# Two graph layers: TensorE takes attention steps in rounds of three instead of two

**Profile.** How to read it: one execution, slowest core, us unless ns; L and a number is a source line. 1 busy time by engine, 2 the same in 40 slices (tenths; PEclk the granted TensorE clock), 3 DMA queues, 4 the chain that set the end, 5 groups by cost and what they waited for, 6 DMA issues and landing times.

```text
span 2863.6 us, 43284 instructions
## 1 busy us (share of the span) xinstructions
PE 2801.0 (98%) x16695; PEld 1030.0 (36%) x16711; DVE 1995.6 (70%) x2296; ACT 1723.9 (60%) x1679; POOL 1749.2 (61%) x796
## 2 busy tenths in 40 slices
PE   8789999999999899999999999999999999999999
PEld 4334444444444233333333333333333333333333
DVE  7896555534443677777777767877776776787776
ACT  2430000002222788878878878887887887888786
POOL 0200000001222789888979978988897997898797
PEclk9899999999999999999999999999999999999999
DMA  7329998850001100100100010010010001001000
GB/s 224 108 77 294 257 271 274 251 185 34 30 33 45 45 5 18 35 19 8 41 26 5 27 45 4 12 41 19 8 42 26 5 27 41 8 12 37 27 1 23
DMA packets 156046, 192.69 MB, mean 67 GB/s; under 512 B 90704, under 2 KB 107088, under 8 KB 154832
## 3 DMA queue, kind: packets, MB, share of 16 engines
q1 hardware_dynamic: 88272, 173.30, 17.9%
q10 hardware_dynamic: 67584, 16.79, 4.9%
HBM read 127.14 MB, written 46.14 MB: 61 GB/s over the span
## 4 chain that ended last, share of the span: by engine, by line
PE 72%; POOL 15%; DVE 6%; issue 4%; ACT 2%; DMA 1%; SPq 0%; DVEq 0%; POOLq 0%; ACTq 0%
PE bank L1382 21%; PE score L1346 17%; POOL work L532 15%; PE score L1209 14%; PE score L1312 6%; PE score L1360 4%; PE score L1298 3%; PE score L1366 3%; DVE work L1114 2%; ACT score L715 1%; PE score L1193 1%; PE bank L1391 1%; DMA work<-work 1%; DVE nodes L892 1%; DVE wide L896 1%
## 5 line engine op out<-in xcount | busy, mean ns | idle before, releaser
L532 POOL TENSOR_TENSOR work<-work 128x1024 f32<-128x1024 f32 x672 | 1584.1, 2357 | 186.6 <-DVE work L1114 103.1
L715 ACT ACTIVATE score<-score,small 128x1024 f32<-128x1024 f32 x1024 | 1183.0, 1175 | 308.3 <-PE score L1346 307.9
L1114 DVE TENSOR_TENSOR work<-score,wide 128x1024 f32<-128x1024 f32 x736 | 884.1, 1220 | 201.7 <-ACT score L715 172.8
L1346 PE MATMUL score<-wide 64*128 64x512 f16 x6144 | 762.5, 379 | 8.2 <-DVE work L1114 5.9
L1382 PE MATMUL bank<-work,nodes 128*64 128x512 f32 x2944 | 731.9, 601 | 0.0
L1346 PEld LDWEIGHTS score<-wide 64*128 64x128 f16 x6144 | 253.2, 94 | 678.8 <-issue 254.4
L1209 PE MATMUL score<-wide,work 128*128 128x512 f16 x2048 | 471.1, 378 | 14.4 <-DVE wide L896 13.4
L516 POOL TENSOR_TENSOR wide<-wide 128x512 bf16 (+1 forms) x64 | 66.5, 1039 | 683.1 <-ACT wide L671 683.1
L1064 DVE SCALAR_TENSOR_TENSOR work<-score,work 128x1024 f32<-128x1024 f32 x256 | 313.5, 1225 | 210.0 <-ACT score L715 209.0
L714 ACT ACTIVATE wide<-score,small 128x1024 f32<-128x1024 f32 x288 | 347.2, 1205 | 35.6 <-PE score L1360 31.5
L1382 PE MATMUL bank<-wide,nodes 128*64 128x512 f32 x1152 | 295.6, 592 | 0.0
(11 more groups left out here) (132 smaller groups left out, 1557.4 us busy)
## 6 DMA issues: line engine op xcount, KB each, us to landing
work<-in_adj_dram SPq DMA_DIRECT2D x128, 512.0 KB, 6.9
adjt_dram<-work SPq DMA_DIRECT2D x32, 512.0 KB, 5.4
wide<-adjt_dram SPq DMA_DIRECT2D x32, 512.0 KB, 3.4
nodes<-in_x_dram SPq DMA_DIRECT2D x8, 1024.0 KB, 12.2
work<-in_x_dram SPq DMA_DIRECT2D x32, 256.0 KB, 4.5
x_dram<-nodes SPq DMA_DIRECT2D x32, 256.0 KB, 4.4
q_dram<-wide SPq DMA_DIRECT2D x32, 256.0 KB, 2.0
wide<-q_dram SPq DMA_DIRECT2D x32, 256.0 KB, 2.5
```

The source lines that it names most:

```text
L532: nc.gpsimd.tensor_tensor(pool_sum, pool_sum, prob[:, shared_place(k) % PB, :, :], ALU.add).then_inc(pool_added, 1)
L715: nc.scalar.activation(sc, sc, ACT.Exp, bias=neg_shift, scale=alpha).then_inc(s_exp, 1)
L1114: nc.vector.tensor_tensor(prob[:, place % PB, :, :].rearrange("p h (t n) -> p h t n", t=TB), score[at % SB][:, :, :].rearrange("p h (t n) ...
L1346: last = nc.tensor.matmul(score[buf][:, e, :], keys[rows, ks, r, kt * P:(kt + 1) * P], qs[r][rows, s, :], start=n == 0, stop=n == 2 and kt ...
```

**Starting point.**

| what | before |
|---|---|
| time, median of three runs | 2873.25 us |
| the profiled execution's own time, and its span | 2865.43 us, 2863.6 us |
| busy: TensorE, VectorE, ScalarE, GpSimd | 98%, 70%, 60%, 61% |
| attention phase (first and last start of the scores, L1346) | 933 to 2842 us |
| GpSimd add (L532), mean of one, count | 2.357 us, 672 |
| VectorE mask (L1114) and own add (L1064), mean of one | 1.220 us, 1.225 us |
| ScalarE exp (L715), mean of one; flip of a mask (L699) | 1.175 us, 0.62 us |

**Task.**

```python
h = relu(layernorm(x))
keys, queries, values = h @ Wks, h @ Wqs, h @ Wvs      # 8 heads of 64
atts = queries @ keys.T / 8
atts = atts - 1e16 * (1 - adj)                          # adj: 0/1 edges, with self loops
atts = softmax(atts)
x = x + einsum(atts, values, Wo)
```

**Change tried.** TOGETHER goes from 2 to 3. The own tiles no longer stand at fixed steps: steps in the last place of a round are chosen (9 for each pair, close to the numbers in OWN), the own tiles are dealt to them and the shared tiles to the others, so that tile(k) is the key tile of step k. OWN, the places of the output matmuls and SUM_UP are other numbers; the waits of the mask loads follow the new order. The number of steps, of own tiles, of score buffers (SB = 3), of product buffers (PB = 4) stays.

```diff
-OWN = (5, 9, 11, 15, 17, 19, 25, 29, 31)
+OWN = (6, 9, 12, 14, 17, 20, 22, 25, 30)
...
-        JOIN, SUM_UP, INVERT, DIVIDE, HIGH, LOW = 1, 3, (6, 8, 10, 13), 14, 16, 17
-        after = {20: 0, 22: 1, 26: 2, 28: 3}
+        JOIN, SUM_UP, INVERT, DIVIDE, HIGH, LOW = 1, 2, (6, 8, 10, 13), 14, 16, 17
+        after = {20: 0, 23: 1, 26: 2, 29: 3}
...
-        TOGETHER = 2
+        TOGETHER = 3
         assert len(ring) % SB == 0 and len(ring) % TOGETHER == 0
-        assert all(at % TOGETHER == 1 for at, (kind, k) in enumerate(ring) if kind == "scores" and k % NT in OWN)
+        lasts = [k for at, (kind, k) in enumerate(ring) if kind == "scores" and at % TOGETHER == TOGETHER - 1 and k % NT > SUM_UP + 2]
+        order = []
+        for r in range(PAIRS):
+            taken = min(combinations([k for k in lasts if k // NT == r], len(OWN)),
+                        key=lambda c: (max(abs(k - r * NT - kt) for k, kt in zip(c, OWN)), sum(abs(k - r * NT - kt) for k, kt in zip(c, OWN))))
+            own_tiles, shared_tiles = list(OWN), list(SHARED)
+            order += [own_tiles.pop(0) if k in taken else shared_tiles.pop(0) for k in range(r * NT, (r + 1) * NT)]
+        def tile(k):
+            return order[k]
+        own_steps = [k for k in range(STEPS) if tile(k) in OWN]
+        shared_steps = [k for k in range(STEPS) if tile(k) not in OWN]
+        chunk_from = [min(k for k in range(NT) if tile(k) // KC == c) for c in range(CH)]
+        chunk_upto = [max(k for k in range(STEPS) if tile(k) // KC <= c) + 1 for c in range(CH)]
...
-                    if k + LEAD in OWN:
-                        flip(qb, k + LEAD)
+                    if k + LEAD < NT and tile(k + LEAD) in OWN:
+                        flip(qb, tile(k + LEAD))
...
-                    if ring[at + 1][0] == "scores" and ring[at + 1][1] % NT in OWN:
-                        block_out(qb, ring[at + 1][1], (at + 1) % SB)
+                    kind, k = ring[at + TOGETHER - 1]
+                    if kind == "scores" and k in own_steps:
+                        block_out(qb, k, (at + TOGETHER - 1) % SB)
                     for a in range(at - TOGETHER, at):
                         gather(qb, first, a)
```

More of the change, by code:

```diff
@@ L24 @@
 from contextlib import ExitStack
+from itertools import combinations
 F32 = mybir.dt.float32
@@ L245, in graph_layers @@
         POOL_ADDS = len(SHARED) - 1
[L247 to L261, removed]
+        assert len(SHARED) * PAIRS % PB == 0 and len(OWN) * PAIRS % OB == 0
         LEAD = 4
-        JOIN, SUM_UP, INVERT, DIVIDE, HIGH, LOW = 1, 3, (6, 8, 10, 13), 14, 16, 17
-        after = {20: 0, 22: 1, 26: 2, 28: 3}
+        JOIN, SUM_UP, INVERT, DIVIDE, HIGH, LOW = 1, 2, (6, 8, 10, 13), 14, 16, 17
+        after = {20: 0, 23: 1, 26: 2, 29: 3}
         ring = []
@@ L272, in graph_layers, with shared_place, own_place, shared_step @@
                 ring.append(("output", after[k]))
-        TOGETHER = 2
+        TOGETHER = 3
         assert len(ring) % SB == 0 and len(ring) % TOGETHER == 0
-        assert all(at % TOGETHER == 1 for at, (kind, k) in enumerate(ring) if kind == "scores" and k % NT in OWN)
+        lasts = [k for at, (kind, k) in enumerate(ring) if kind == "scores" and at % TOGETHER == TOGETHER - 1 and k % NT > SUM_UP + 2]
[11 more added lines that the diff above has]
+        chunk_upto = [max(k for k in range(STEPS) if tile(k) // KC <= c) + 1 for c in range(CH)]
+        def shared_place(k):
+            return shared_steps.index(k)
+        def own_place(k):
+            return own_steps.index(k)
+        def shared_step(place):
+            return place // len(shared_steps) * STEPS + shared_steps[place % len(shared_steps)]
+        def own_step(place):
+            return place // len(own_steps) * STEPS + own_steps[place % len(own_steps)]
         def projected(g, idx, s):
@@ L406, in load_mask @@
             def load_mask(qb, c):
-                sp.wait_ge(p_masked, STEPS * qb + STEPS - NT + KC * (c + 1))
+                sp.wait_ge(p_masked, STEPS * qb + chunk_upto[c])
                 settled(sp)
@@ L523, in _ @@
                     for n in range(1, len(SHARED)):
-                        k = r * NT + SHARED[n]
+                        k = shared_steps[r * len(SHARED) + n]
                         pool.wait_ge(p_masked, STEPS * (qb + 1) + k + 1)
@@ L704, in exps @@
                         continue
-                    if k + LEAD in OWN:
-                        flip(qb, k + LEAD)
+                    if k + LEAD < NT and tile(k + LEAD) in OWN:
+                        flip(qb, tile(k + LEAD))
                     act.wait_ge(s_ready, STEPS * (qb + 1) + k + 1)
                     sc = score[at % SB][:, :, :]
-                    if k % NT in OWN:
+                    if k in own_steps:
                         place = own_place(k)
-                        used = own_tile(place - OB)
+                        used = own_step(place - OB)
                         if place >= OB or not first:
@@ L1058, in add_own @@
                 pair = PAIRS * qb + k // NT
-                if k % NT == OWN[0]:
+                if own_place(k) % len(OWN) == 0:
                     dve.wait_ge(den_done, pair + 1)
@@ L1062, in add_own @@
                 else:
-                    dve.wait_ge(p_masked, STEPS * (qb + 1) + own_tile(own_place(k) - 1) + 1)
+                    dve.wait_ge(p_masked, STEPS * (qb + 1) + own_step(own_place(k) - 1) + 1)
                     nc.vector.scalar_tensor_tensor(out=own_sum, in0=sc, scalar=float(EDGE_BYTE), in1=own_sum,
@@ L1067, in join @@
             def join(qb, r):
-                dve.wait_ge(p_masked, STEPS * (qb + 1) + NT * r + OWN[-1] + 1)
+                dve.wait_ge(p_masked, STEPS * (qb + 1) + own_steps[(r + 1) * len(OWN) - 1] + 1)
                 dve.wait_ge(pool_added, POOL_ADDS * (PAIRS * qb + r + 2))
@@ L1102, in masks @@
                     r, kt = k // NT, k % NT
-                    if r == 0 and kt % KC == 0:
-                        dve.wait_ge(mask_in[kt // KC], 16 * (qb + 1))
+                    if k in chunk_from:
+                        dve.wait_ge(mask_in[chunk_from.index(k)], 16 * (qb + 1))
                     dve.wait_ge(s_exp, STEPS * qb + k + 1)
-                    if kt in OWN:
+                    if k in own_steps:
                         add_own(qb, k, score[at % SB][:, :, :])
@@ L1109, in masks @@
                         place = shared_place(k)
-                        used = shared_tile(place - PB)
+                        used = shared_step(place - PB)
                         if place >= PB or not first:
                             dve.wait_ge(pv_done, PB + STEPS * qb + used + 1)
-                        dve.wait_ge(pool_added, POOL_ADDS * (PAIRS * qb + used // NT + 1) + max(SHARED.index(used % NT), 1))
+                        dve.wait_ge(pool_added, POOL_ADDS * (PAIRS * qb + used // NT + 1) + max(shared_place(used % STEPS) % len(SHARED), 1))
                         nc.vector.tensor_tensor(prob[:, place % PB, :, :].rearrange("p h (t n) -> p h t n", t=TB),
                                                 score[at % SB][:, :, :].rearrange("p h (t n) -> p h t n", t=TB),
-                                                mask[:, :, kt // 2, :, kt % 2].unsqueeze(1).broadcast_to([P, 2, TB, P]), ALU.mult).then_inc(p_masked, 1)
+                                                mask[:, :, tile(k) // 2, :, tile(k) % 2].unsqueeze(1).broadcast_to([P, 2, TB, P]), ALU.mult).then_inc(p_masked, 1)
                     if r or not first:
@@ L1339, in scores @@
             def scores(qb, k, buf):
-                r, kt = k // NT, k % NT
-                if kt == 0:
+                r, kt = k // NT, tile(k)
+                if k % NT == 0:
                     pe.wait_ge(q_in[r], 16 * (qb + 1))
@@ L1383, in values @@
                                             nodes[:, kt, (2 * r + e) * HD:(2 * r + e + 1) * HD],
-                                            p[:, e, :], start=kt == 0, stop=kt == NT - 1)
+                                            p[:, e, :], start=k % NT == 0, stop=k % NT == NT - 1)
                 last.then_inc(pv_done, 1)
@@ L1445, in _ @@
             for at in range(-TOGETHER, 0):
-                values(NB - 1, ring[at][1])
+                gather(NB, False, at)
             def output_last(r, pairs):
```

**Forecast.** The prediction took TensorE to bound the attention phase; 49 us of saved turns, mostly eaten by GpSimd's pace, late score buffers and the join, summed to about -3 us: 2870 us, no change, range 2848 to 2893.

**Effect.** Change in run time: +2.0%.

The changed kernel takes 2932.34 us (median of four runs, 2928.00 to 2933.78); the kernel before, beside it, 2874.24 us. The ratio is 1.0199, 95% interval 1.0186 to 1.0213: about 58 us slower.

What follows compares the result with a forecast made beforehand.

Steps and rivals of the forecast that it cites:

- The saving of fewer turns: TensorE in attention: each turn from scores to values and back costs about 0.28 us; rounds of three save 49 us overall.
- GpSimd's pace: Pairs of heads without output matmuls already run at GpSimd's add rate, so each gains at most 0.7 us, not 1.5.
- The chain of exponentials and add: Masked rounds: four exponentials and an add free the third score buffer late, about 0.1 us per tile; mask flips cost more.
- the join at a pair's start blocks VectorE and adds 0 to 1 us: At each pair's start, VectorE's joining of the two denominator sums was to hold it up, costing 0 to 1 us.
- three short pairs end 0 to 0.7 us ahead, the first pair about even or 1 us behind: Net per query block: the three pairs without output matmuls gain 0 to 0.7 us; the first loses up to 1 us.
- The other side: Slower case: exponentials and add stall TensorE 0.2 us more per masked round, losing some 20 us, 2892 us; slower given 0.35.

**Why the prediction was wrong.**

The time came out at 2932 us where no change, 2870 us, and at most 2893 us was forecast.

**The cause.** The kernel got slower because in rounds of three all three score buffers are filled at once, and the work of ScalarE and VectorE that frees them stands in fixed queues that no longer fit between one round and the next. It happens in two places. At the starts of the 32 pairs, ScalarE's copy of the finished pair's values and then VectorE's join of the denominators stand ahead of the exp and the mask of step 2 (the pair's third, counted from 0): with the copy one step later and the join left out the kernel took 2887.2 us, 45 us less (with the copy alone later 2910.8, with the join alone left out 2930.7). In masked rounds (the last of the three steps is an own tile, for which ScalarE takes exp twice) the second exponential frees the third buffer late: with that one left out it took 2897.9 us, 34 us less. With all of it out it took 2856.3 us, 76 us less, and was 0.6% under the kernel before. These kernels, but for the one with the copy alone later, leave out a part of the softmax's denominator: they show what the parts cost and are not for use.

**The saving of fewer turns** (0.28 us for each turn between scores and values, 22 turns fewer in a block, 49 us in all) holds in kind. In the traces a round of three without a masked tile takes 4.78 us where one of two takes 3.27: two against three rounds is 9.56 against 9.81 us, 0.25 us for each round saved, 44 us over 176. That the kernel with the three hindrances out ends 17 us under the one before, with some 4 us a block of stalls (32 us over eight) still in its trace, is near that: 44 less 32 would be 12.

**GpSimd's pace** (a pair without outputs can give at most 0.7 us, as its adds need 56.34 us) was not what bound the kernel. Those pairs got longer, 57.9 to 59.1 us, with GpSimd's adds waiting for VectorE's masks 164 us in the middle 1800 us, where it was 99 us before. Whether that pace would have capped the gain is not settled: in the kernel with all three hindrances out these pairs take 55.8 to 57.3 us, two of three under the 56.34, but that kernel has no join, and the 56.34 hold a wait of 1.48 us for it.

**The chain of exponentials and add** (0.1 us for each masked tile, 0.36 us for six rounds in the first pair) was read rightly: most masked rounds alternate between 5.18 and 5.35 us, 0.09 us in the mean over the unhindered one, and those of the first pair that a flip hinders are 5.30 to 5.75 us, 0.12 to 0.57 over it (two more, with outputs beside them, lose about 0.6). Single rounds of the other pairs lose 0.60 to 0.67 us, where ScalarE's cast (0.59 us) or VectorE's division (0.68 us) for the pair before stands in the same chain; these were not counted. About 6 us a block was lost there, where the counts come to some 5.

**The step that failed** is "the join at a pair's start blocks VectorE and adds 0 to 1 us", and with it "three short pairs end 0 to 0.7 us ahead, the first pair about even or 1 us behind". Each start lost about 2 us, 8 us a block. The short pairs ended 0.8 to 2.1 us behind and the first pair 3.3 behind. Two things were missing. ScalarE's copy was not in the sum at all: in rounds of two it stood behind all exps that had scores, and waited 3.9 us between 1000 and 2800 us of the trace; in rounds of three the exp of step 2 already has its scores and stands behind it, and the copy's waits came to 58.5 us. And the pair boundary falls inside a round for two pairs of four, so that values wait 0.69 us for the copy in between. The join does cost, but only behind the copy: leaving it out gave nothing with the copy in place, and 23.5 us once the copy was moved.

**The other side** was named with a time of 2892 us, for an extra wait of 0.2 us in each masked round. That wait did not come: masked rounds lost about 1 us a block more than counted, and what else was lost beyond the forecast came from the starts of the pairs.

**What stays open.** The last stalls were not taken away one by one: that the rest of the distance to an unhindered kernel is the wait for the copy inside a round and a few late adds is read from the trace, not tried.

**What to carry to other kernels.**

Before work is grouped into larger rounds, go through what else stands in the queues of the engines that free the buffers, at the seams above all (a copy between two accumulations, a join of sums), and ask of each whether what stands behind it already has its inputs under the new grouping; what waited without harm before now holds up work that is ready. Keep the seams of the work on the seams of the rounds, so that one accumulation's last part and the next one's first do not share a round (here read from the waits, not tried). And when one waiting instruction is taken away and nothing comes back, take away the next one too before it is called innocent: here two stood one behind the other, worth nothing and 22 us singly and 45 us together.

**What the runs showed of the hardware.**

VectorE's add of two fp32 operands of 128x1024 took 1.225 us with one operand in PSUM and one in SBUF. With the exponential in place left out and the own tiles added from SBUF, so that both operands lay in SBUF, it took 2.548 us in the mean of 256, and GpSimd's add rose from 2.358 to 2.660 us; that one edit, meant to take work off ScalarE, made the kernel 130 us slower. Two operands in SBUF are not slow by themselves. In the same kernel 7 of the 256 adds found GpSimd standing still, and they took 1.224 to 1.226 us; one of them, timeline without TensorE's rows:

```profile
1521.56 2.35 POOL L552 TENSOR_TENSOR work<-work 128x1024 f32<-128x1024 f32 x1 [1.17 <-DVE work L1137]
...
1524.34 1.23 DVE L1087 SCALAR_TENSOR_TENSOR work<-wide,work 128x1024 f32<-128x1024 f32 x1 [1.85 <-ACT wide L735]
...
1528.03 2.37 POOL L552 TENSOR_TENSOR work<-work 128x1024 f32<-128x1024 f32 x1 [4.12 <-DVE work L1137]
```

In 8 more GpSimd's add began 0.08 to 0.11 us after VectorE's; VectorE's took 1.20 to 1.23 us and GpSimd's 3.30 to 3.36. In the other 241 GpSimd was already adding, and VectorE's took 2.63 us in the mean. The join, also with both operands in SBUF, took 1.22 us, and GpSimd stands still while it runs. The Trainium skill says that a VectorE instruction with two SBUF inputs contends with a GpSimd instruction that reads SBUF ("SBUF — State Buffer", Who interferes with whom); the run agrees.
